# Sixteen heads of a gated delta-rule attention between two expert FFNs: the heads' steps in another order on every engine, and one more wait ahead of the gate weights' load

**Profile.** How to read it: one execution, slowest core, us unless ns; L and a number is a source line. 1 busy time by engine, 2 the same in 40 slices (tenths; PEclk the granted TensorE clock), 3 DMA queues, 4 the chain that set the end, 5 groups by cost and what they waited for, 6 DMA issues and landing times. The chain is left out here.

```text
span 1786.9 us, 26954 instructions
## 1 busy us (share of the span) xinstructions
PE 1600.9 (90%) x9328; PEld 1172.5 (66%) x9328; DVE 1039.5 (58%) x1663; ACT 813.7 (46%) x2431; POOL 492.4 (28%) x802
## 2 busy tenths in 40 slices
PE   7999997567989988988998998798977889999999
PEld 4555553345777777777777777677766777555555
DVE  4222232367788888888888888888676312322222
ACT  2111111465686676677677667567563320211110
POOL 1000000015245345435525525535435300000000
PEclk9999998689999999999999999899999889999999
DMA  7211120002011012012112211201213235021111
GB/s 264 59 49 53 49 67 26 11 1 52 23 48 41 28 47 54 26 50 59 38 39 51 54 35 38 63 15 40 54 63 98 54 130 221 9 70 53 48 53 53
DMA packets 131926, 102.11 MB, mean 57 GB/s; under 512 B 58224, under 2 KB 112304, under 8 KB 130512
## 3 DMA queue, kind: packets, MB, share of 16 engines
q1 hardware_dynamic: 131792, 100.39, 18.7%
HBM read 79.78 MB, written 20.59 MB: 56 GB/s over the span
## 5 line engine op out<-in xcount | busy, mean ns | idle before, releaser
L1086 PE MATMUL bank<-KQ,front 128*128 128x128 f32 x1792 | 250.8, 295 | 27.0 <-issue 10.4
L1086 PEld LDWEIGHTS bank<-KQ,front 128*128 128x128 f32 x1792 | 236.1, 208 | 48.3 <-issue 38.1
L973 PE MATMUL proj<-xT,wqkv 128*128 128x512 f32 x384 | 189.5, 639 | 26.0 <-DVE front L2518 21.2
L2518 DVE SCALAR_TENSOR_TENSOR front<-proj,pall,front 128x1022 f32<-128x1022 f32 x144 | 183.8, 1276 | 34.8 <-ACT front L1824 12.1
L3237 POOL TENSOR_TENSOR front<-front 128x512 f32<-128x512 f32 (+6 forms) x112 | 59.1, 528 | 500.8 <-PE bank L1086 289.4
L2674 DVE TENSOR_TENSOR KQ<-KQ,front 128x1024 f32<-128x1024 f32 x112 | 176.2, 1573 | 7.8 <-PE bank L1086 7.4
L616 DVE TENSOR_TENSOR front<-proj,front 128x512 f32<-128x512 f32 (+1 forms) x52 | 35.9, 691 | 199.9 <-issue 162.1
L973 PEld LDWEIGHTS proj<-xT,wqkv 128*128 128x128 f32 x384 | 74.4, 205 | 111.5 <-issue 76.9
L3239 POOL TENSOR_TENSOR front<-front 128x512 f32<-128x512 f32 x112 | 135.6, 1211 | 0.0
L474 ACT ACTIVATE front<-proj 128x512 f32<-128x512 f32 (+1 forms) x52 | 31.0, 597 | 221.2 <-PE proj L400 221.2
L616 DVE TENSOR_TENSOR front<-bank,front 128x512 f32<-128x512 f32 (+1 forms) x48 | 33.2, 691 | 165.3 <-issue 149.8
(11 more groups left out here) (218 smaller groups left out, 3353.4 us busy)
## 6 DMA issues: line engine op xcount, KB each, us to landing
front<-ct_scr SPq DMA_DIRECT2D x32, 256.0 KB, 3.3
m_img<-back SPq DMA_DIRECT2D x16, 512.0 KB, 3.2
back<-t_img SPq DMA_DIRECT2D x16, 512.0 KB, 5.3
inv<-t_img SPq DMA_DIRECT2D x16, 512.0 KB, 4.3
o_scr<-obuf SPq DMA_DIRECT2D x15, 512.0 KB, 3.4
wqkv<-in_wqkv SPq DMA_DIRECT2D x16, 384.0 KB, 4.1
front<-in_w_gu SPq DMA_DIRECT2D x2, 2816.0 KB, 14.6
front<-o_scr SPq DMA_DIRECT2D x11, 512.0 KB, 6.6
```

What stands on the lines that cost most here:

```text
L973: m = te.matmul(FF[:, b, :], wqkv[:, h % 2, j, k, :], xT[:, k, b * T:(b + 1) * T], start=(k == 0), stop=(k == KB - 1))
L1086: m = te.matmul(dst, suf[:, c * P:(c + 1) * P], right, start=True, stop=True)
L2518: ve.scalar_tensor_tensor(conv[:, :, d:T], FF[:, :, 0:T - d], pall[:, h, 4 * j + 3 - d:4 * j + 4 - d], conv[:, :, d:T], ALU.mult, ALU.add) ...
```

**Starting point.**

- time, median of 3 runs: 1783.39 us (1777.72 to 1785.42)
- profiled execution, its own time: 1788.75 us
- profiled execution, span: 1786.9 us, 26954 instructions
- TensorE busy: 1600.9 us, 90%
- VectorE busy: 1039.5 us, 58%
- ScalarE busy: 813.7 us, 46%
- GpSimd busy: 492.4 us, 28%
- mean granted TensorE clock: 0.952

**Task.**

```python
x = x + 0.5 * ffn(layernorm(x))
x = x + attn(layernorm(x))
x = x + 0.5 * ffn(layernorm(x))

def attn(x):                                  # 16 heads, 128 wide
    q, k, v = (silu(causal_conv4(x @ W.T)) for W in (Wq, Wk, Wv))
    v_hat = k @ Wsv.T                         # per head
    e = v_hat - v
    s = (l2(e), l1(e), 1 - cos(v_hat, v))     # three statistics of a token and head
    beta = sigmoid(mlp_b(s)); amp = mlp_a(s)
    g = -exp(A_log) * softplus(k/|k| * amp + dt_bias)
    # over the 512 tokens, S is 128x128 of a head:
    #   S = S * exp(g_t); delta = (v_t - k_t S) * beta_t; S = S + k_t delta; o_t = q_t S
    o = o / rms(o) * norm_w * sigmoid(x @ Wg1.T @ Wg2.T + bg2)
    return o @ Wo.T
```

**Patch.** The lists of all five engines are written in another order. TensorE, VectorE, GpSimd and SyncE run the same steps as before with the same operands; ScalarE has 18 table loads fewer (37 instead of 46 of each of the two). SyncE's lists now use `turn(t)`: for heads 0 to 4 each turn issues one head's loads and transfers in one fixed order; behind it `finish()` goes on by hand. One wait is new: `gate_weights(h)` waits for both batches of `c_gate(h - 2)`, and not only for batch 1.

```diff
             @live
             def gate_weights(h):
+                sy.wait_ge(*gm[0].of(h - 2))
                 sy.wait_ge(*gm[1].of(h - 2))
                 sy.dma_start(wg2[:, h % 2, :], a["Wg2T"][h]).then_inc(s_wg[h % 2], 16)
...
                 taps_q(t - 2)
-                beta_inv(t - 3)
                 o_sum(t - 5)
-                norms(t - 3)
-                o_scale(t - 5)
+                soft_sum(t - 3)
+                err(t - 2)
                 chunk_decay(t - 4)
                 t_mkq(t - 4, 6)
```

More of the change, by code:

```diff
@@ L792, in turn @@
             def turn(t):
[L793 to L801, removed]
-            def finish():
[L804 to L852, removed]
+                weights(t - 5)
+                gate_weights(t - 8)
+                spill(t - 11)
+                t_out_w(t - 9)
+                t_out_t(t - 9)
+                t_in_m(t - 9)
+                t_in_t(t - 9)
+                m_out(t - 8)
+                m_in(t - 8)
+            def finish():
                 spill(3)
@@ L894, in finish @@
                 t_in_t(9)
-                gate_weights(10)
[L896 to L904, removed]
+                m_out(10)
+                spill(8)
+                m_in(10)
+                t_out_w(10)
+                t_in_m(10)
+                t_out_t(10)
+                t_in_t(10)
+                weights(14)
+                gate_weights(10)
                 gate_weights(11)
@@ L936, in finish @@
                 t_in_m(14)
+                gate_weights(14)
                 t_in_t(14)
-                spill(12)
                 o_load_a()
@@ L1780, in finish @@
                 o_part(12, 4, 8)
+                c_oT(15, 0)
                 o_part(13, 4, 8)
@@ L2050, in begin @@
                 tap_v(0)
+                silu_v(0)
                 tap_q(0)
-                silu_v(0)
+                v_rows(0)
+                vhat_sq(0)
+                v_sq(0)
                 silu_q(0)
-                v_rows(0)
-                v_sq(0)
-                vhat_sq(0)
                 k_sq(0)
@@ L2901, in finish @@
                 o_sum(9)
+                t_mkq(10, 6)
+                err(12)
+                chunk_decay(10)
+                soft_sum(11)
                 o_scale(9)
-                t_mkq(10, 6)
+                c_r(10, 0, 0)
+                i_ts(10, 4)
                 k_norm(11, 0)
-                soft_sum(11)
-                chunk_decay(10)
-                err(12)
-                i_ts(10, 4)
                 k_norm(11, 1)
                 decayed(11)
+                c_fin(9, 0)
+                c_fin(9, 1)
@@ L2958, in finish @@
-                norms(12)
                 c_r(10, 0, 3)
                 c_r(10, 1, 3)
-                soft_sum(12)
-                c_r(11, 1, 0)
-                c_r(11, 0, 0)
-                err(13)
                 chunk_decay(11)
                 t_mkq(11, 6)
+                soft_sum(12)
+                err(13)
                 k_norm(12, 0)
@@ L3072, in finish @@
-                taps_q(15)
+                t_mkq(13, 5)
+                c_s(12, 0, 2)
                 c_s(12, 1, 2)
-                c_s(12, 0, 2)
-                beta_inv(14)
-                t_mkq(13, 5)
-                soft_low(14)
                 c_r(12, 1, 3)
                 c_r(12, 0, 3)
-                i_ts(13, 4)
+                taps_q(15)
                 chunk_decay(13)
-                soft_sum(14)
-                norms(14)
                 t_mkq(13, 6)
                 k_norm(14, 0)
-                err(15)
+                soft_sum(14)
```

1371 lines of the change are left out of this document (694 added, 677 removed).

**Predicted.** TensorE was taken to set the time, with only its idle time to win back. 14 us in the turns, 0 in the beginning and 10 in the finish made 24: 1783.39 to 1759 us, 8-in-10 range 1737 to 1781.

**After the run.** Change in run time: -2.5%.

The changed kernel takes **1737.34 us**, median of 4 runs (1732.93 to 1741.30); the kernel before took 1783.02 beside it. The ratio is **0.9745**, 95% interval 0.9719 to 0.9770: 45.7 us faster, where 24 were forecast.

The account below looks back on a forecast made before the run.

Parts of the forecast that it names:

- The turn's idle time: Ten turns: t_mkq 6 no longer meets o_norm, i_tr starts earlier; 2.0 us in each of seven turns, 14 us.
- The late spill: Turns with spill of heads 0, 1 and 2: o_sq waits for its landing, nearly the whole gain lost, nothing taken.
- The finish: Finish of the attention: 10 us gained, 6 from an earlier c_r and 4 from head 14; bounds 3 and 20.
- The 6.20 wait: Finish: TensorE's wait for c_r shrinks because t_mkq of level 5 now stands ahead of soft_res; 6 us.
- The 4 us for head 14: Finish: three blocks of the product with Wo fill most of nine waits in head 14's recurrence, 4.6 us in all.
- The clock: Level 3 in each turn: half-clock dip costing 0.8 us or more, left as it is, so nothing gained.
- a rival that was given 0.10: Turns: the clock dip goes too, 8 to 14 us more, 1745 to 1751; 0.10 shared with a finish at its bound.
- Table loads at nothing: ScalarE: removing eighteen table loads, 23 us of its time, gains nothing; bounds 0 and 23.
- The wait of `gate_weights` at nothing: SyncE: the new wait is for a c_gate a turn old, so it costs nothing.
- The beginning at nothing: Beginning of the attention: SyncE's new order gains 0; bounds 5.4 us gained or lost.
- SyncE's queue: Rival: three loads ahead of t_out_w in five turns delay the inversion's return; 5 us off the gain, 1764.
- VectorE at a worse place: Rival: soft_res holds VectorE, 4.1 us a turn more, 1814; slower in either way 0.09.

Follow-up runs that it names:

- b1: Kernel before with VectorE's o_scale moved behind chunk_decay and t_mkq of level 6 in the turn: 1768.43 us, ratio 0.9909.
- a2: Changed kernel with VectorE's o_scale put back ahead of chunk_decay and t_mkq of level 6: 1758.28 us, ratio 0.9862 to the kernel before.
- a3: Changed kernel with spill as first step of SyncE's turn, ahead of weights and gate_weights: 1732.84 us, ratio 0.9721 to the kernel before.
- f1: Kernel before with two c_r steps put ahead of t_mkq(11, 5) and norms(12) on VectorE in the finish: 1782.40 us, ratio 0.9995.
- f2: Kernel before with t_mkq(11, 5) and norms(12) put ahead of soft_low(12) on VectorE in the finish: 1781.16 us, ratio 0.9965.
- b6: Kernel before with c_gate of batch 0 moved behind i_last, ahead of g_z, and ScalarE's c_th moved accordingly: 1771.32 us, ratio 0.9931.
- b5: Kernel before with only the added wait of gate_weights for batch 0 of c_gate(h - 2): 1783.54 us, ratio 0.9999.
- a9: Changed kernel with spill first in SyncE's turn and t_out_t ahead of t_in_m for heads 7, 10 and 13: 1733.62 us, ratio 0.9691 to before.
- a0: The changed kernel itself run again, nothing altered: 1735.92 us, ratio 0.9707 to the kernel before.

**Why the prediction was right, and where it was not.**

**The turn's idle time: right.** The step from VectorE's order to `i_tr` came out as worked out (16.03 against 16.2 us behind `p_q`), and so did the cause: b1 removes the meeting of `t_mkq` 6 with `o_norm` by one move, a2 brings it back. Ten turns lost 12.5 us of idle time; 14 were forecast. The sum is nearer than its terms: the fifth to the ninth turn lost 1.5 to 1.9 us each where 2.0 were put, the three with a late spill 0.7 to 1.3 where nothing was put, the first and the last 0.6 and 0.7. One reading of the prediction shows nothing: `i_ts` at 0.71 us, given for operations with an input from PSUM, had no operation of GpSimd beside it. `taps_q`, three of them in 3.91 us beside `soft_res` (1.28 each is the mean of all), shows what was meant.

**The late spill: right in kind, too large.** `o_sq` waited for the landing (2.05 us). The three turns lost 0.8 to 1.2 us to it and not the whole gain of 2.0; a3 gave these 3.0 us back.

**The finish: right in sum, not in its terms.** 10 were forecast, 10.9 us of idle time came. The 6.20 wait is gone from the change, but f1 and f2 show that it was not one hold worth 6 us: behind it stood others of 3 to 4, so in the order of before two moves of VectorE bring only 2 to 3. In the change TensorE's waits for `c_r` in the finish fell from 12.4 to 5.6 us; the other 4 us are spread over many waits. The 4 us for head 14 did not come: its nine waits still sum to 4.4 us, three blocks of the product with Wo between them or not. Two of them in the change, with the block of L1167 between:

```profile
1348.10 0.49 PE L1139 MATMUL bank<-R,back 128*128 128x128 f32 x2 [0.44 <-DVE R L2690]
1348.43 1.89 PE L1167 MATMUL proj<-front 128*128 128x256 f32 x8
...
1351.82 0.46 PE L1130 MATMUL bank<-St,KQ 128*128 128x128 f32 x2 [0.60 <-ACT ot L1970]
```

**The clock: the step that failed.** "I leave it where it is" was a term of nothing, with 0.8 or more a turn in a rival that was given 0.10. It measured 1.6 us a turn, some 14 in nine turns, by difference about 5 in the beginning (mean clock 0.82 to 0.85, more work in the same time) and 9.5 in the finish (busy time 332.2 to 322.7): with the FFNs 29.3 us over the span, more than all the idle time. The price of 0.8 had been put as a lower bound, from a row that begins behind the fall (at 671.36; the stretch from 669.30 to 671.36 was at a mean of 0.79 already). The rival's ground, that level 3 "stays where it was in the turn", looked at the place of the fall and not at what stood ahead of it. Two parts of the change each took the stretch from most of the turns when tried alone in the kernel before: the shorter wait (six of ten, b1) and the large matmul among small ones (nine of ten, b6). Why four turns of b1 kept it while six did not, with the same work, stays open. One thing that the trace of before shows bears on it: its ten falls follow each other at 64.84 to 64.86 us (estimated from the mean clock of slices of 1 us), while its turns take 64.60 to 65.25, so that the fall comes 0.75 to 1.36 us behind the start of a turn. When the clock falls does not follow from the list of steps alone, and a move that changes the length of a turn also changes where in it a fall can come; no run here separates that from what stands ahead of the fall.

**Table loads at nothing: half right.** Put back ahead of `o_sq`, a pair costs 1.5 of its 2.57 us a turn. Where they stood in the kernel before, they were not tried alone; so what the 18 that were removed are worth is not shown; by this price it is 15 us at most.

**The wait of `gate_weights` at nothing: right** (b5, in the order of before). **The beginning at nothing: right for its idle time** (53.9 us in both); that its length came out the same (0.4 us) is luck, 4.8 us more work against a better clock. **SyncE's queue**: the DMA waits came, at heads 7, 10 and 13, from the order of `t_in_m` ahead of `t_out_t` and not from the three loads that the rival named (a3 to a9); they were 0.60, 1.37 and 0.58 us in the first profile. **VectorE at a worse place**: it did not come; the hold fell on `o_sum`, in which nothing was due.

**What to carry to other kernels.**

When a meeting on a shared resource holds up the bound engine, look for the one operation whose start lets the other one run, and put it behind: one moved step gave a third of this gain. Then read the next wait behind it, since it takes over where the first ends: 1.0 of 1.5 us came through in b1, and 1.7 and 2.9 of 6 in the finish. And price the granted clock with the idle time: compare the busy time of the same matmuls in two stretches at different clock before calling a dip somebody else's.

**What the runs showed of the hardware that was not expected.**

The same turn, with the same matmuls in the same order, ran at a mean clock of 1.00 or 0.97 within one execution (b1: 57.56 and 59.18 us of busy time). The fall came behind a wait of 2.68 us (a2), behind waits for a DMA of 1.65 us (a0) and 1.37 (the change), and in the kernel before behind a row of small matmuls without a wait at that place. It did not come behind a wait for a DMA of 1.40 us in the tenth turn of a0, nor behind the waits of up to 0.97 us in the sixth turn of the change: the length of the wait alone does not decide. The falls of the kernel before kept a beat of 64.85 us that its turns of 64.60 to 65.25 did not. A VectorE product of 8 columns took 0.16 us by itself (`o_scale`) and 2.32 us beside GpSimd's `soft_res`.
